# A transformer layer on one core: the loop over the two middle batches written out on every engine

**Trace summary.** The page is one execution under the profiler, slowest core; times in us unless marked ns, Lnnn a source line. Parts: engine busy times, 40 slices in busy tenths (PEclk is TensorE's granted clock), DMA queues, the critical chain, the costliest instruction groups (busy, mean ns, idle before and its releaser), DMA issues.

```text
span 235.7 us, 4846 instructions
## 1 busy us (share of the span) xinstructions
PE 201.8 (86%) x1534; PEld 110.9 (47%) x1534; DVE 165.9 (70%) x354; ACT 126.6 (54%) x250; POOL 107.2 (45%) x207
## 2 busy tenths in 40 slices
PE   6866997689499989797999897989988999997595
PEld 2331642245255445444845464437544654552384
DVE  2458899475487798866699797686777987620773
ACT  8337227366284575753636757636475574646040
POOL 7765227989232656732316568322152442234300
PEclk9999999999999999999999999999999999999999
DMA  6806740306611303073051130750511000010001
GB/s 170 290 4 154 179 74 0 136 1 195 83 51 23 71 3 137 20 206 52 8 113 42 29 136 0 200 73 2 113 40 33 2 5 1 0 49 0 0 0 47
DMA packets 16787, 16.16 MB, mean 69 GB/s; under 512 B 1889, under 2 KB 15425, under 8 KB 16769
## 3 DMA queue, kind: packets, MB, share of 16 engines
q1 hardware_dynamic: 16769, 15.93, 27.2%
HBM read 8.59 MB, written 6.95 MB: 66 GB/s over the span
## 4 chain that ended last, share of the span: by engine, by line
PE 49%; DVE 12%; DMA 12%; POOL 9%; issue 7%; ACT 6%; SPq 2%; POOLq 1%; ACTq 0%; DVEq 0%
PE o L234 11%; PE st L220 8%; DMA kx<-k_scr 8%; PE nat L207 7%; DVE m_row L486 5%; PE misc L286 4%; PE nat L202 4%; PE misc L261 3%; PE misc L294 3%; DMA k_scr<-parts 3%; ACT pT L749 3%; PE nat L394 2%; ACT parts L772 2%; SPq L1013 1%; POOL xn L942 1%
## 5 line engine op out<-in xcount | busy, mean ns | idle before, releaser
L486 DVE TENSOR_REDUCE m_row<-nat 128x1 f32<-128x512 f32 (+3 forms) x176 | 104.3, 634 | 21.4 <-PE nat L207 19.8
L749 ACT ACTIVATE pT<-st 128x512 f32<-128x512 f32 x160 | 89.7, 593 | 45.5 <-PE st L220 44.8
L220 PE MATMUL st<-qx,kx 128*128 128x512 bf16 (+3 forms) x256 | 60.9, 301 | 4.2 <-ACT pT L749 3.1
L207 PE MATMUL nat<-kx,qx 128*128 128x512 bf16 (+3 forms) x256 | 62.5, 299 | 0.0
L910 POOL TENSOR_SCALAR_AFFINE_SELECT pT<-pT 128x512 f32<-128x512 f32 (+1 forms) x80 | 41.7, 544 | 39.2 <-ACT pT L749 39.2
L202 PE MATMUL nat<-mask,ident 128*128 128x128 bf16 (+2 forms) x176 | 43.0, 244 | 9.2 <-DMA kx<-k_scr 5.6
L234 PE MATMUL o<-pT,v_aug 128*32 128x256 f32 (+3 forms) x512 | 38.1, 436 | 2.0 <-POOL pT L910 1.9
L220 PEld LDWEIGHTS st<-qx,kx 128*128 128x128 bf16 x256 | 21.6, 97 | 26.3 <-ACT pT L749 13.1
L202 PEld LDWEIGHTS nat<-mask,ident 128*128 128x128 bf16 x176 | 17.1, 97 | 27.8 <-issue 9.4
L207 PEld LDWEIGHTS nat<-kx,qx 128*128 128x128 bf16 x256 | 23.7, 98 | 10.3 <-issue 2.7
L234 PEld LDWEIGHTS o<-pT,v_aug 128*32 128x32 f32 x512 | 14.2, 109 | 24.2 <-issue 16.6
(11 more groups left out here) (99 smaller groups left out, 203.8 us busy)
## 6 DMA issues: line engine op xcount, KB each, us to landing
qx<-q_scr SPq DMA_DIRECT2D x9, 192.0 KB
kx<-k_scr SPq DMA_DIRECT2D x9, 192.0 KB
q_scr<-parts SPq DMA_DIRECT2D x3, 384.0 KB, 2.4
k_scr<-parts SPq DMA_DIRECT2D x3, 384.0 KB, 2.7
qx<-q_scr SPq DMA_DIRECT2D x3, 384.0 KB
kx<-k_scr SPq DMA_DIRECT2D x3, 384.0 KB
x_sb<-in_x SPq DMA_DIRECT2D x1, 768.0 KB, 7.7
q_scr<-parts SPq DMA_DIRECT2D x3, 256.0 KB, 2.5
```

Source lines behind the costliest of these rows:

```text
L207: mm = pe.matmul(o3[:, a, :], qx[:, h, P * j:P * j + P], kx[:, h, 0:w], start=False, stop=True, skip_group_check=True)
L220: mm = pe.matmul(st_b[ST_SEQ[g * NS + i]][:, c:c + T - P * kb], kx[:, h, P * kb:P * kb + P], qx[:, h, P * kb:T], start=True, stop=True)
L486: dve.reduce_max(m_row[:, g % 2, NB * a0 + j:NB * (a0 + n - 1) + j + 1:NB], nat_b[NAT_SEQ[g * NN + i]][:, 0:n * w].rearrange("p (a k) -> p ...
L749: act.activation(pT[:, g % 2, i, 0:w], st_b[ST_SEQ[g * NS + i]][:, 0:w], ACT.Exp, scale=SCALE).then_inc(exp_done, 1)
```

**Timings so far.**

- time, median of 3 runs: 238.45 us (238.41 to 239.41)
- profiled execution: 237.48 us, its span 235.7 us
- instructions in the profile: 4846
- TensorE (PE) busy: 201.8 us, 86%
- VectorE (DVE) busy: 165.9 us, 70%
- ScalarE (ACT) busy: 126.6 us, 54%
- GpSimd (POOL) busy: 107.2 us, 45%
- TensorE's granted clock: full in all 40 slices
- DMA of instructions: 18 packets, 0.23 MB

**Reference program.**

```python
def layer(x):                                  # x: (4, 512, 128), float32
    n = layernorm(x)
    Q, K, V = n @ W_q.T, n @ W_k.T, n @ W_v.T  # 16 heads of width 8, rotary positions on Q and K
    scores = rope(Q) @ rope(K).T * 8 ** -0.5   # per head, 512 x 512
    scores = where(causal, finfo.min, scores)
    x = x + (softmax(scores) @ V) @ W_o.T
    n = layernorm(x)
    h = silu(n @ (w_gate / 127).T) * (n @ (w_up / 127).T)
    return x + h @ (w_down / 127).T
```

**Patch.** The five hardware loops become Python loops. `body` is thus emitted for batch 1 and for batch 2 with `b` a Python integer: no counter, no register arithmetic, no branch, and a constant in each wait and in each address. What is computed, the tiles, the order of the work on each engine, and the semaphores are as before. Where a helper asks whether `u` or `b` is an integer, it now finds one; in GpSimd's `wait` that leaves out the register and the extra wait on `clear_done`.

```diff
-            with pe.Fori(1, B - 1) as b:
+            for b in range(1, B - 1):
                 body(b, False, False)
...
-            with dve.Fori(1, B - 1) as b:
+            for b in range(1, B - 1):
                 body(b, False, False)
...
-            with act.Fori(1, B - 1) as b:
+            for b in range(1, B - 1):
                 body(b, False, False)
...
-            with pool.Fori(1, B - 1) as b:
+            for b in range(1, B - 1):
                 body(b, False, False)
...
-            with sp.Fori(1, B - 1) as b:
+            for b in range(1, B - 1):
                 body(b, False, False)
```

**Predicted.** TensorE, busiest and fixed in order, bounds the loop, which shortens only at its waits or where register work slows its sequencer. Split maxima 1.0 us plus keys about 1.0 us off 238.45 us gave 236.4 us, range 234.4 to 238.6 us.

**Effect.** Change in run time: -0.96%.

| | before | after |
|---|---|---|
| median, 18 runs each, taken together | 239.23 us (237.96 to 241.20) | 237.07 us (234.53 to 238.16) |
| ratio, with its 95% interval | | 0.9904 (0.9879 to 0.9928) |
| profiled execution, its span | 237.48 us, 235.7 us | 237.54 us, 235.8 us |
| TensorE's mean granted clock in the profiled execution | 1.00 | 0.971 |
| instructions executed | 4846 | 4193 |

The kernel became faster by 1.0%, 239.23 x (1 - 0.9904) = 2.3 us, where 2.0 us were forecast; the new median lies inside the range.

What follows compares the result with a forecast made beforehand.

Steps and rivals of the forecast that it cites:

- The sum: Whole kernel: savings at TensorE's waits for split maxima and for keys, together about 2.0 us of 238.45 us.
- The step on register arithmetic: In GpSimd's splitting of row maxima, removing register arithmetic shortens the four operations from 1.04 to 0.84 us.
- The term for the splittings: TensorE's four waits for GpSimd's split row maxima, 4.0 us in all, shorten by 4 x 0.25 = 1.0 us.
- The term for the keys: TensorE's two waits for the next batch's keys, 2.4 us: loads come about 1.0 us earlier through maxima and SyncE's stores.
- The half by the maxima: Within the keys' loading: constants save 0.25 us of maxima in each pass, so the loads come earlier.
- The other side: Fetching the body's second copy stops five engines 0.72 us each, to about 242 us; slower by over 0.5%: chance 0.10.

Runs made afterwards that it cites:

- the last two experiments: All five loops written out, against the kernel before: with the splittings' register waits and second waits back, 0.9972; with second waits and constants loaded into registers, 0.9961.

**Why the prediction was right, and where its mechanism was wrong.**

**The main cause.** In the loop, GpSimd's helper put a second wait, on a semaphore long fulfilled, ahead of every wait on a number in a register; with constants that wait is gone. Each of the four small operations that split a group's row maxima stood behind such a pair, and one wait of the pair was an instruction of its own between two operations. The four took 1.04 us from first start to last instead of 0.84 or 0.85 us: 0.35 us from one to the next instead of 0.28. TensorE's transpose of the maxima waits for the last of them, four times in the two middle batches, and its waits fell from 4.0 to 2.6 us of a gain of 2.1 us in those batches at the same clock. With GpSimd's loop alone written out the kernel took 0.9924 of the time before (0.9882 to 0.9965), most of the change's 0.9904; with the four other engines' loops written out and GpSimd's kept it took 0.9997 (0.9958 to 1.0035), no measurable gain. And with everything written out and only this pair put back at the splittings' waits, the numbers loaded as constants into a register, the ratio was 0.9961 (0.9938 to 0.9984): this alone gives back (0.9961 - 0.9904) x 239.23 = 1.4 us of the 2.3 us gained. The two ratios' intervals don't meet, but they leave that share uncertain by more than half a microsecond either way. That the pair of waits costs this is shown; that it is the second wait, and not the register in the first, that makes an instruction of its own necessary is argued, not tested apart.

**The sum, right, in part by luck.** Forecast were a gain of 2.0 us and a time of 236.4 us; 2.3 us and 237.07 us were measured, the latter against a median of before of 239.23 us in the runs taken together, not the 238.45 us of the three runs known at first. Of the two terms of 1.0 us each, the first was about right; the second stood for something that the loop doesn't cost, and other gains filled its place.

**The step on register arithmetic, wrong in its mechanism.** The prediction said that register arithmetic on the path to TensorE's waits is what the change removes. It read the spacing of GpSimd's operations rightly (1.04 against 0.84 us) and gave the difference to the arithmetic, though the diff also took away a wait per register. With the second waits and constants moved into a register the four operations took 1.04 us; with the second waits and register arithmetic also 1.04 us. The arithmetic adds nothing to that spacing: a register instruction takes 29 to 37 ns and runs while the operation of 0.20 us ahead of its wait is under way. The separate wait does, (1.04 - 0.84) / 3 = about 0.07 us each: the next operation started 0.15 us after the end of the one ahead instead of 0.09 us. The Trainium skill, Perfetto Trace Analysis, "Identifying Dependency Chains", says that ahead of an instruction that waits on multiple engines, EventSemaphore instructions may be put in for the further conditions. The trace agrees that further waits become instructions, here even where both semaphores are raised by GpSimd itself: its helper's waits made 54 of them with the second waits put back and 22 with constants alone, 32 more in the eight splittings concerned.

**The term for the splittings, about right.** It was put at 4 x 0.25 = 1.0 us. TensorE's wait fell by 1.4 us, 0.35 us each time. The four splittings that it waits for are not the one that the prediction had measured: two of them became 0.19 us shorter and two 0.28 us (from 1.12 to 0.84 us, as one operation took 0.29 us in the loop and 0.20 us after). The rest of the 0.35 us may come from GpSimd's operations ahead of them, whose waits had lost their second half too; that wasn't tested.

**The term for the keys, wrong.** It gave another 1.0 us to an earlier loading of the next batch's keys, half by the maxima and most by a store of SyncE that took 1.13 us in one pass and 0.41 us in the other. The half by the maxima was counted twice: the way to the keys begins where TensorE turns the maxima, and TensorE reaches its wait for the keys 10.6 to 10.7 us after the same turning, before and after the change, so maxima that come earlier move both and leave the wait as it is. The store was an accident of one profiled execution taken for a cost of the loop. From the turning to the keys it took 12.09 us in the first pass before and 11.34 us after, which is the gain that the term promised, but 11.68 us before and 12.06 us after in the second; TensorE's two waits for the keys summed to 2.4 us before and 2.2 us after. With SyncE's loop alone written out a store took 1.14 us again, and the kernel 1.0002 of the time (0.9973 to 1.0031).

**What filled the place of that term.** The two middle batches became 2.10 us shorter in the profiled executions, from 96.48 to 94.38 us at full clock: 0.37 us on the way from the turned maxima to the keys, where the stores vary, and 1.73 us in the rest. Of the 1.73 us, GpSimd's loop alone written out brings 1.64 us, and the other four together 0.39 us (the two overlap). Putting only the splittings' register waits back, with everything else written out, takes 1.23 us of it away, 0.3 us of that in one odd step, and 1.6 us of 2.3 us in the timed runs. Some 0.5 us thus remain for GpSimd's other waits (ahead of the clearing of the exponentials, of the rotated parts, of the root) and for the other four engines. How much each of these carries stays open: it is below what these runs resolve.

**The other side, ruled out.** The fear was that the second copy of the body, which has to be fetched, stops engines by 0.72 us each, to about 242 us. The code brought two packets and 0.04 MB more, and the time fell. The reverse claim, that branches are what a loop costs, isn't borne out either: at its loop's back edge the steps of TensorE follow each other at 121.52 and 121.73 us without a gap, and with TensorE's loop alone written out the kernel took 0.9994 of the time (0.9959 to 1.0028). The Trainium skill, Runtime: NRT & Kernel Launch, "Instruction fetch mechanics", says that a taken branch whose target is out of the prefetched window stalls the engine for a fetch, and gives this as a reason to write loops out. The trace shows no such stall at this back edge; whether its target lay outside that window no run here shows, so the rule is not refuted.

**What to carry to other kernels.**

Before a loop is written out, look for what its waits consist of: a helper that puts a second, always fulfilled wait beside each wait on a register cost about 0.07 us here at each small operation of a chain on GpSimd, which counts where such a chain stands between two engines. Write out the one engine whose chain another engine waits for, and test it alone; the other four loops brought code and no time that the runs resolve here. Whether the loop without the second wait would have done as well wasn't tried.

And compare stretches at the same granted clock, not whole spans: two profiled executions with the same span hid a gain of 2 us.

**What the runs showed of the hardware.**

Executions of one and the same kernel differ in the granted clock: among the 23 runs of the kernel before that stand beside the last two experiments, the mean of an execution lay between 0.971 and 1.000, and the one at 1.000 was the fastest of them, 237.52 us, while the two at 0.971 took 239.81 and 240.06 us. The clock isn't all of it: the two slowest, 240.46 and 240.54 us, had 0.979. In the profiled execution of the kernel after, the clock averaged 0.93 over the first 70 us, so mostly the upper of its two levels, 2.4 GHz, and partly the lower, with TensorE busy for 53.58 of 70 us; the kernel before, with the same program there and TensorE busy for 53.78 us, had 1.00. Over the two middle batches, with 89.05 of 94.40 us busy, it was 1.00 after too. The spread of the times, about 1%, is as large as the effect studied here, and only several runs of both kernels on one chip, or stretches at full clock, can tell it.
